# Two attention stages rewritten as one software-pipelined block each, working on pairs of heads

## What was changed

Both stages are computed by the new function `attention_stream`. There is one block for the whole stage, and all engines walk through the same steps g; each step handles one pair of heads, and the transposition, projections, output projection and layer norm of the quads are put at fixed offsets (`AT`) between the pairs. The weights' columns are reordered on the host so that the two heads of pair c lie at the same place of the upper and the lower 64 channels; one masked copy of the keys then serves both. Each pair has one maximum, one subtraction, one exponential and one copy over two banks, and scores have one pair of banks (before: three single banks). The loop over quads is unrolled. The input is transposed straight from X, and the residual and the output bias are added on GpSimd.

```diff
-def att_tensor(...)     # with att_scalar, att_vector, att_buffers, attention_phase
...
+def attention_stream(nc, k, d, kind):
...
+    AT = dict(X=-6, K=-5, Q=-4, V=-3, T=NP + 1, O=NP + 2) if own else dict(K=-6, X=-5, Q=-4, V=-3, T=NP + 1, O=NP + 3)
+    FIRST, LAST = -6, PAIRS + AT["O"] - NP + 2
...
+        pair = lambda g: g if 0 <= g < PAIRS else None
+        quad_at = lambda g, w: (g - AT[w]) // NP if (g - AT[w]) % NP == 0 and 0 <= (g - AT[w]) // NP < NQ else None
...
+            @block.tensor
+            def _(pe):
+                def scores(p):
+                    n, c = divmod(p, NP)
+                    pe.wait_ge(q["kz_ready"], p + 1)
...
+                    if p:
+                        pe.wait_ge(q["scores_used"], p)
...
+                    for e in range(2):
+                        pe.matmul(ps[:, e, :], mask[0], mask[1], start=True, stop=False)
+                    for b in range(QB):
+                        for e in range(2):
+                            side = slice(e * P // 2, (e + 1) * P // 2)
+                            ins = pe.matmul(ps[:, e, tok(b)], qT[side, n % 2, tok(b)], kz[side, p % 3, tok(b)], start=False, stop=(b == QB - 1))
+                    ins.then_inc(q["scores_done"], 1)
+
+                def weighted(p):
+                    n, c = divmod(p, NP)
+                    pe.wait_ge(q["pt_used"], p + 1)
...
+                    for e in range(2):
+                        h = 2 * c + e
+                        for b in range(QB):
+                            ins = pe.matmul(weighed(p // GP)[:, b, h % G, :], pT[:, p % 2, e, tok(b)], vo[:, n % 2, b, h, :],
+                                            start=(h % G == 0 and b == 0), stop=(h % G == G - 1 and b == QB - 1))
+                    ins.then_inc(q["pv_done"], 1)
+
+                def transposed(p):
+                    pe.wait_ge(q["probs_ready"], p + 1)
+                    if p:
+                        pe.wait_ge(q["pt_used"], p)
+                    for e in range(2):
+                        for b in range(QB):
+                            ins = pe.transpose(ps[:, 2 + e, tok(b)], prob[:, p % 3, e, b, :], ident[:, :])
+                    ins.then_inc(q["pt_done"], 1)
...
+                for g in range(FIRST, LAST):
+                    if pair(g + 1) is not None:
+                        scores(g + 1)
...
+                    if pair(g - 1) is not None:
+                        weighted(g - 1)
+                    if pair(g) is not None:
+                        transposed(g)
...
+            @block.scalar
+            def _(act):
+                for g in range(FIRST, LAST):
...
+                    if pair(g) is not None:
+                        act.wait_ge(q["pt_done"], g + 1)
...
+                        act.copy(pT[:, g % 2, :, :], ps[:, 2:4, :]).then_inc(q["pt_used"], 1)
...
+                    if pair(g + 1) is not None:
+                        act.wait_ge(q["scores_used"], g + 2)
+                        pr = prob[:, (g + 1) % 3, :, :, :]
+                        act.activation(pr, pr, ACT.Exp, scale=scale).then_inc(q["probs_ready"], 1)
...
+                def shifted(p):
+                    dve.wait_ge(q["scores_done"], p + 1)
+                    top = mx[:, p % 2, :]
+                    ch.link(dve.tensor_reduce(top, both_scores, AX.X, ALU.max))
...
+                    dve.tensor_tensor(to, both_scores, bc(top.unsqueeze(2), [P, 2 * QB, T]), ALU.subtract).then_inc(q["scores_used"], 1)
...
+                def split(p):
...
+                    dve.tensor_scalar(kz[:, p % 3, :], kT[:, n % 2, :], only(c), None, ALU.mult).then_inc(q["kz_ready"], 1)
...
+                for g in range(FIRST, LAST):
+                    if pair(g + 1) is not None:
+                        shifted(g + 1)
+                    if pair(g - 1) is not None and g % GP == 0:
+                        finish(g // GP - 1)
...
+                    if pair(g + 2) is not None:
+                        split(g + 2)
...
+        s.barrier()
...
-                attention_phase(nc, k, dict(weights=cross0, ahead=[], stored=later, ctx=context, masks=masks), "cross0")
+                attention_stream(nc, k, dict(weights=cross0, ahead=[], stored=[later], ctx=context, masks=masks), "cross0")
...
-            attention_phase(nc, k, dict(weights=causal, ahead=[key_tiles], null=null), "causal")
+            attention_stream(nc, k, dict(weights=causal, ahead=[key_tiles], stored=[], null=null), "causal")
...
+def in_halves(a, dh):
+
+    n = a.shape[1] // dh
+    return a.reshape(a.shape[0], n // 2, 2, dh).transpose(0, 2, 1, 3).reshape(a.shape)
```

More of the change, by code:

```diff
@@ L958, in drained @@
         pe.wait_ge(self.used, self.n)
[L965 to L1018, removed]
@@ L1021, in att_scalar @@
[L1021 to L1036, removed]
@@ L1039, in att_vector @@
[L1039 to L1079, removed]
@@ L1082, in att_buffers @@
[L1082 to L1088, removed]
 class Ternary:
@@ L1116, in rounded @@
         return dve.tensor_scalar(self.wb[:, w, :], t, -MAGIC, None, ALU.add)
-def attention_phase(nc, k, d, kind):
+def attention_stream(nc, k, d, kind):
     X, ident, neghalf = k["X"], k["ident"], k["neghalf"]
-    H, dh, G = dict(cross0=(8, 16, 4), causal=(16, 8, 8), cross1=(16, 64, 1))[kind]
+    H, dh, G = dict(cross0=(8, 16, 4), causal=(16, 8, 8))[kind]
+    own = kind == "causal"
     scale = float(dh) ** -0.5
[L1125 to L1132, removed]
+    KC = 1 if own else 2
+    NO = 1 if own else 2
+    NQ = NB // QB
+    NP = H // 2
+    PAIRS = NQ * NP
+    GP = G // 2
+    o_k, o_v = C, C + KC * C
+    o_o = o_v + KC * C
     o_s = o_o + NO * C
+    AT = dict(X=-6, K=-5, Q=-4, V=-3, T=NP + 1, O=NP + 2) if own else dict(K=-6, X=-5, Q=-4, V=-3, T=NP + 1, O=NP + 3)
+    FIRST, LAST = -6, PAIRS + AT["O"] - NP + 2
+    XS = 2 if own else 4
     with ExitStack() as ctx:
@@ L1136, in attention_phase @@
         W, rows = d["weights"].W, d["weights"].rows
[L1137 to L1141, removed]
+        wq = W[:, 0:C]
+        wk = W[:, o_k:o_k + KC * C].rearrange("p (k n) -> p k n", k=KC)
+        wv = W[:, o_v:o_v + KC * C].rearrange("p (k n) -> p k n", k=KC)
+        wo = W[:, o_o:o_o + NO * C].rearrange("p (k n) -> p k n", k=NO)
+        bq, bk = W[:, o_s:o_s + 1], W[:, o_s + 1:o_s + 2]
+        only = lambda i: W[:, o_s + 2 + i:o_s + 3 + i]
+        xT = s.sb("xT", [P, XS, QT])
+        qT = s.sb("qT", [P, 2, QT])
+        kT = s.sb("kT", [P, 2, QT])
+        kz = s.sb("kz", [P, 3, QT])
+        vo = s.sb("vo", [P, 2, QB, H, dh + 1])
+        prob = s.sb("prob", [P, 3, 2, QB, T])
+        pT = s.sb("pT", [P, 2, 2, QT])
+        mx = s.sb("mx", [P, 2, 2 * QB])
+        rec = s.sb("rec", [P, QB, G])
+        osb = s.sb("osb", [P, 2, QB, P])
+        oT = s.sb("oT", [P, QT])
+        xb = s.sb("xb", [P, 2, QB, C])
         res = s.sb("res", [P, QB, C])
@@ L1145, in attention_phase @@
         rstd = s.sb("rstd", [P, QB])
[L1146 to L1155, removed]
+        mneg = None if own else s.sb("mneg", [P, 2, QT], BF16)
@@ L1161, in attention_phase @@
[L1161 to L1170, removed]
-            def schedule(quad, now, before):
-                work = {h: [] for h in range(-1, H + 1)}
-                if now:
-                    work[-1] += [("x", 0)]
-                if before:
-                    work[-1] += [("y", 0)]
-                if now:
-                    work[-1] += [("n", 0), ("q", 0)]
-                    for c in range(1, NC):
-                        work[2 * c - 2] += [("q", c)]
-                    for c in range(NC):
-                        work[min(2 * c + 5, H)] += [("o", c)]
-                order = [w for h in range(-1, H + 1) for w in work[h] if w[0] != "y"]
-                return order, work, {w: n + 1 for n, w in enumerate(order)}
@@ new lines, in attention_stream @@
+        A_BANK, D_BANK = ps[:, 6, :], ps[:, 7, :]
+        both_scores = ps[:, 0:2, :].rearrange("p e (b t) -> p (e b) t", b=QB)
+        weighed = lambda i: ps[:, 4 + i % 2, 0:QB * G * (dh + 1)].rearrange("p (b g d) -> p b g d", b=QB, g=G)
+        tok = lambda b: slice(b * T, (b + 1) * T)
+        wide = lambda t: t.rearrange("p (b c) -> p b c", b=QB)
+        pair = lambda g: g if 0 <= g < PAIRS else None
+        quad_at = lambda g, w: (g - AT[w]) // NP if (g - AT[w]) % NP == 0 and 0 <= (g - AT[w]) // NP < NQ else None
@@ new lines, in attention_stream, with filled @@
+        BY_ACT = ("X", "K", "Q", "T") if own else ("X", "T")
+        a_at, d_at = {}, {}
+        for g in range(FIRST, LAST):
+            for w in ("X", "K", "Q", "V", "T", "O"):
+                n = quad_at(g, w)
+                if n is not None:
+                    table = a_at if w in BY_ACT else d_at
+                    table[w, n] = len(table) + 1
+        def filled(pe, w, n):
+            if w in BY_ACT:
+                if a_at[w, n] > 1:
+                    pe.wait_ge(q["a_used"], a_at[w, n] - 1)
+                return A_BANK
+            if d_at[w, n] > 1:
```

(269 more changed lines are left out.)

217 lines of the change are left out of this document (10 added, 207 removed).

## What the kernel has to compute

```python
# first cross attention (H=8, dh=16): source is the context, a key mask and a query mask
q = (x @ W_tgt.T + b_tgt) * mask[:, None]
k, v = split(ctx @ W_src.T + b_src); k, v = k * mask[:, None], v * mask[:, None]
s = q_h @ k_h.T + where(mask == 0, NEG, 0)       # per head h
o_h = softmax(s * dh ** -0.5) @ v_h
x = layernorm(x + concat(x, o) @ W_out.T + b_out)
# causal attention (H=16, dh=8): source is x itself, lower-triangular mask
q, k, v = split(x @ W_attn.T + b_attn)
x = layernorm(x + concat_h(softmax((q_h @ k_h.T + causal) * dh ** -0.5) @ v_h) @ W_proj.T + b_proj)
```

## The kernel as it stood

| | |
|---|---|
| time, median of 3 (lowest to highest) | 2453.71 us (2448.74 to 2459.28) |
| the profiled execution: time, span | 2459.38 us, 2457.6 us |
| mean granted TensorE clock | 0.934 of full speed |
| busy: PE, PEld, DVE, ACT, POOL | 2000.3, 1265.9, 1900.2, 1351.8, 1234.3 us |

### One profiled run, no edit

How to read it: one execution, slowest core, us unless ns; L and a number is a source line. 1 busy time by engine, 2 the same in 40 slices (tenths; PEclk the granted TensorE clock), 3 DMA queues, 4 the chain that set the end, 5 groups by cost and what they waited for, 6 DMA issues and landing times. The chain is left out here.

```text
span 2457.6 us, 32530 instructions
## 1 busy us (share of the span) xinstructions
PE 2000.3 (81%) x10535; PEld 1265.9 (52%) x10535; DVE 1900.2 (77%) x3472; ACT 1351.8 (55%) x2344; POOL 1234.3 (50%) x1145
## 2 busy tenths in 40 slices
PE   3888888888888888888689998887999799955753
PEld 1333333333333333377446666664888688933542
DVE  3999999999999999665588878843665467677777
ACT  4777777777777776232255555542343345424655
POOL 2999999999999999600386545501000001010001
PEclk8999999999999999897789999999888899978996
DMA  3544444444444445300200000001000021000000
GB/s 128 192 156 146 155 165 152 148 158 165 150 152 158 159 153 166 122 1 1 99 1 1 1 5 11 1 1 49 22 1 0 22 74 44 2 1 1 1 1 18
DMA packets 70255, 183.23 MB, mean 75 GB/s; under 512 B 21072, under 2 KB 22992, under 8 KB 69200
## 3 DMA queue, kind: packets, MB, share of 16 engines
q1 hardware_dynamic: 70096, 181.27, 21.9%
HBM read 166.58 MB, written 14.68 MB: 74 GB/s over the span
## 5 line engine op out<-in xcount | busy, mean ns | idle before, releaser
L800 POOL TENSOR_TENSOR m_hc<-m_h,m_rows 128x512 f32<-128x512 f32 x512 | 650.6, 1292 | 39.6 <-DVE m_h L743 20.2
L854 PE MATMUL m_ps<-m_hc,ident 128*128 128x512 f32 x1024 | 520.7, 613 | 88.7 <-POOL m_hc L800 59.4
L743 DVE TENSOR_TENSOR_SCAN m_h<-m_dA,m_ps 128x512 f32<-128x512 f32 x336 | 398.2, 1201 | 37.9 <-PE m_ps L870 33.9
L854 PEld LDWEIGHTS m_ps<-m_hc,ident 128*128 128x128 f32 x1024 | 173.1, 191 | 327.8 <-POOL m_hc L800 210.4
L820 ACT ACTIVATE m_dA<-m_dt,m_A 128x508 f32<-128x508 f32 x336 | 237.0, 715 | 69.3 <-DVE m_h L743 68.2
L790 POOL TENSOR_TENSOR m_dBu<-m_dtu,m_rows 128x512 f32<-128x512 f32 x176 | 230.8, 1312 | 2.8 <-POOLq L79 2.8
L743 DVE TENSOR_TENSOR_SCAN m_h<-m_ps,m_dBu 128x512 f32<-128x512 f32 x176 | 213.5, 1213 | 0.6 <-POOL m_dBu L790 0.4
L731 DVE TENSOR_TENSOR m_ps<-m_ps,m_rows 128x512 f32<-128x512 f32 x256 | 178.5, 697 | 16.4 <-PEq L79 3.9
L2454 PE MATMUL q_ps<-q_junk,q_bits 128*128 128x256 bf16 x837 | 112.9, 283 | 77.1 <-DVE q_junk L2494 76.3
L820 ACT ACTIVATE m_ps<-m_dt,m_A 128x508 f32<-128x508 f32 x176 | 120.2, 683 | 47.2 <-DVE m_h L743 47.2
L2454 PEld LDWEIGHTS q_ps<-q_junk,q_bits 128*128 128x128 bf16 x837 | 74.5, 101 | 109.7 <-DVE q_junk L2494 97.6
(11 more groups left out here) (377 smaller groups left out, 4719.5 us busy)
## 6 DMA issues: line engine op xcount, KB each, us to landing
m_rows<-m_rows_dram SPq DMA_DIRECT2D x128, 1024.0 KB, 5.3
keys_dram<-X SPq DMA_DIRECT2D x32, 256.0 KB, 5.6
key_tiles<-keys_dram SPq DMA_DIRECT2D x32, 256.0 KB, 4.0
values_dram<-values_stage SPq DMA_DIRECT2D x16, 256.0 KB, 2.0
values<-values_dram SPq DMA_DIRECT2D x8, 512.0 KB, 7.2
X<-in_x SPq DMA_DIRECT2D x2, 1024.0 KB, 6.4
m_taps<-in_mamba_taps SPq DMA_DIRECT2D x4, 512.0 KB, 7.5
context<-in_ctx SPq DMA_DIRECT2D x1, 2048.0 KB, 14.4
```

What stands on the lines that cost most here:

```text
L743: dve.tensor_tensor_scan(h[:, g % H_SLOTS, :], decay_of(g), term_of(g), 0.0, ALU.mult, ALU.add).then_inc(q["scan_done"], 1)
L800: pool.tensor_tensor(hc[:, g % 6, :], h[:, g % H_SLOTS, :], row_of(g, 1), ALU.mult).then_inc(q["hc_done"], 1)
L854: pe.matmul(ps[:, g % MC, :], ident[:, :], hc[:, g % 6, :], start=(i < MC), stop=(i >= NK - MC)).then_inc(q["acc_done"], 1)
```

## Forecast, written ahead of the run

TensorE was taken to bound both stages: causal 150 and cross 98 us of work, plus filling and draining (12, 15) and hand-over (12, 7), made 174 and 120 us, 43 and 35 us less: 2376 us, range 2356 to 2400 us.

## On the chip

The edit saved 1.7% of the run time.

The changed kernel takes 2412.62 us (median of 4, 2408.44 to 2413.63) against 2453.97 us for the kernel before beside it: a ratio of 0.9826, with a 95% interval of 0.9811 to 0.9842. It is 41 us faster; 78 us were forecast. The profiled executions differ by 46.0 us in span (2457.6 and 2411.6 us).

A forecast was written before the change was run, and what follows sets the result against it.

The forecast's parts named there:

- The cost of a pair at full clock: Per pair of heads: 42 matmuls at 0.112 us (4.7 us), less 0.6 us for scores: 4.1 us, quad work extra.
- The scores over 64 rows: Score matmuls in both stages: 0.074 us each over 64 rows, so a pair's 16 save about 0.6 us.
- the clock to hold: TensorE in both stages: expected at full clock, as the last cross attention already runs in this form at 0.98.
- The hand-over: One pair of score banks passed between VectorE and TensorE without a spare: perhaps 0.4 us per pair, 12 and 7 us.
- Filling and draining: Start and end of each stage's stream, both on the path: about 12 us causal, 15 us cross.
- The forecast way to a slower kernel: Array halves not overlapping (29 us), bank hand-over keeping clock at 0.87 (62 us): about 2470 us; slower: chance 0.03.

## Afterwards

### Why the prediction was half right

The main cause of the outcome: the change gains by taking away the boundaries between quads and by halving the rows of the score matmuls, and gives back 30 us because the masked copy of a pair's keys stands behind the previous pair's maximum and subtraction in VectorE's program, on the chain that TensorE waits for. With only the copy moved to the start of the VectorE step, the kernel took 2382.5 us, against 2412.6 us as changed and 2453.7 us before. The forecast was 2376 us.

**The cost of a pair at full clock was right.** The forecast was 5.1 us per causal pair, with the quads' work and the hand-over of the score banks in it, so 32 pairs in about 163 us. In the middle of the causal stage the changed kernel passes 178 matmul instructions in 20 us; a pair with its share of quad work has 1456 / 32 = 45.5 of them, 5.1 us. Two small errors cancel in it: with the copy moved, and TensorE never idle there, 937 instructions pass in 100 us, so the work of a pair is 4.9 us where 4.7 were forecast, and the waits are 0.2 us where 0.4 were.

**The scores over 64 rows were right within a quarter.** Forecast: 48 pairs x 0.6 us = 29 us. With the scores put back to 128 rows the kernel took 2439.2 us, so they are worth 26.6 us; with the copy moved in both kernels they are worth 22.2 us (2404.6 against 2382.5 us). The halves of the array do overlap: in the changed kernel's trace, inside a block of scores at full clock, the matmuls of a pair's two heads start 7 ns apart, and the next two 0.11 us later. With the copy moved, a causal score takes 62.3 / 512 = 0.122 us over 128 rows and 39.0 / 512 = 0.076 us over 64. The Trainium skill (TensorE: Matmul & The Clock Gate, Part 3) says that matmuls on different groups of rows run at the same time; the traces agree.

**The failed step was "the clock to hold".** The forecast took the clock from the last cross attention, which runs in pairs at 0.98, and priced all work as at full clock. The two stages of the changed kernel ran at 0.90 and 0.89. The sum had 248 us of work for TensorE (150 causal, 98 cross) and 46 us in which it stands still (27 for filling and draining, 19 for the hand-over of the score banks). Measured, the two stages have 286.6 us of busy time and 45.4 us of idle time: the idle time was right in sum (22.6 us ahead of the scores' masks and 22.8 us elsewhere, two smaller errors that cancel), and the whole miss of 38 us lies in work that took longer (an estimate, as the profile models where a matmul ends). As the clock is either 1.2 or 2.4 GHz here, a mean of 0.90 over 134 us is 2 x 0.10 x 134 = 27 us at the lower level, and 0.89 over 198 us is 44 us: 71 us at half speed, which can account for at most 35 of the 38 us. The Trainium skill (TensorE: Matmul & The Clock Gate, Part 1) says that the engine's own activity sets its clock, at one of these two levels; the trace agrees on the levels: the causal stage had clock 1.00 in 1818 to 1820 us and 0.50 in 1822 to 1824 us.

**The hand-over was right in size, but not in its cause.** It was put at "perhaps 0.4 us per pair", 19 us in all, for a chain seen as scores, maximum and subtraction. TensorE waited 22.6 us ahead of the scores' masks, for the copies. The diff shows this fourth link: `split(g + 2)` is the last work of a VectorE step that begins with `shifted(g + 1)`, and the next scores wait for `kz_ready`. In the steady causal cycle of 4.68 us the copy holds the last 0.53 us; in cross attention query, mask and output work of the quads stands ahead of it too, and TensorE waited up to 2.4 us. With the copy moved, the waits at that place were 8.9 us.

**Moving the copy gives back wait and clock, about half each.** The two stages get 28 us shorter by it, 11.9 us in idle time and 16.1 us in busy time, with the same number of matmul instructions. At clocks of 0.93 and 0.93 they are at the lower level for 17 and 26 us instead of 27 and 44; these 28 us fewer at half speed are worth at most 14 us. The split is an estimate from one execution of each kernel, but the mean clock over the whole program moved in all four: 0.947 to 0.950 with the copy moved, 0.944 and 0.945 as changed. What lowers the clock is only in part shown. Two useless matmuls ahead of most waits raised it to 0.93 and 0.96 in the profiled stages, so what TensorE does in the gaps counts. Whether the smaller work of 64-row scores counts too stays open: with 128-row scores the profiled stages had 0.93, but the other three executions a mean clock no higher than the changed kernel's; with the copy moved as well, the 128-row scores had 0.950 to 0.954.

**Filling and draining were right as idle time, but they run at the low clock.** They were put at 12 us for the causal stage. Outside the masks TensorE is idle there for 11.0 us, and for 12.1 us with the copy moved. But in that kernel the clock is 0.78 in the stage's last 51 us, and the stage takes 184 us instead of the forecast 174, while the cross stage takes its 120. The kernel with the copy moved still misses the forecast by 6 us, and these 10 us of the causal stage cover it.

The forecast way to a slower kernel, halves of the array that do not overlap and a clock held low by the hand-over, came true in part: the halves do overlap, but the clock was low (0.90 and 0.89, where 0.87 was feared).

### What to carry to other kernels

When a loop is turned into a stream with one buffer between two engines, write down the closed chain from a buffer's filling to its next filling, with everything that stands between these points in the program order of each engine, not only what depends on the data. Work that does not depend on the buffer belongs where its engine waits anyway: here moving two lines to the start of the step gave 30 us. And a stage's clock is not to be taken from another stage before its gaps are known: where a chain just missed feeding TensorE, the kernel paid about twice, 12 us in idle time and 16 us in slower work.

### What the runs showed of the hardware

TensorE's clock fell inside a steady stream. From 1760 to 1820 us the changed kernel's causal stage runs at 1.00, and TensorE waits for the copy six times, 0.17 to 0.90 us each. Yet at 1822 us the clock was at 0.50, and the last two waits before it were of 0.17 us. The waits from 1760 to 1820 us, and the slices around the fall:

```profile
PE causal_ps L1102 <- DVE causal_kz L1266: 2.2, 6, 0.9
...
1818.00:1820.00 2.00, 2.00 (x28) 1.88 (x24) 1.16 (x1) 0.93 (x1) 0.00 (x0) 1.00 0.00 0
1820.00:1822.00 2.00, 1.83 (x16) 1.48 (x16) 1.68 (x3) 0.36 (x1) 0.00 (x0) 0.97 0.00 0
1822.00:1824.00 2.00, 2.00 (x14) 1.34 (x14) 0.00 (x0) 1.61 (x2) 0.00 (x0) 0.50 0.00 0
```

Going from the 128-row masks to the 64-row scores holds the weight loads up for 0.42 us at clock 1.00, 16.0 us in the causal stage of the changed kernel, with no engine to wait for; with scores over 128 rows in the same place such time came to 0.8 us. The Trainium skill (TensorEngine Tiling (Array Packing), Key Properties) says that a change of the tiling drains the engine; the hold of 0.42 us fits this.
